# Value sums of an attention kernel: one block of 512 queries for each key tile, or two halves of 256 at two places

### What does this kernel compute?

```python
attn = jnp.einsum('bhnd,bhmd->bhnm', q * scale, k)   # 16 heads, 2048 queries, 1601 keys
attn = jax.nn.softmax(attn, axis=-1)
out = jnp.einsum('bhnm,bhmd->bhnd', attn, v)
...
x = x + out.transpose(0, 2, 1, 3).reshape(B, N, C) @ proj_w + proj_b
```

### What was edited?

The value sums of a key tile are issued as two halves of 256 queries. The first half stays behind the second score and its max product, the second half comes behind the third score and its max product, ahead of the fourth score. The third score so comes behind half of the value sums, where it came behind all of them. The wait for the exponentials stands ahead of the first half, and the signal that the value sums are done behind the second. VectorE's copy of the finished sums moves from place 3 of a key tile to place 4.

```diff
-            def weigh(u, kt):
+            def weigh(u, kt, half):
 
                 vb, g, r = u // G, u % G, rows(kt)
                 par = (KT * u + kt) % 2
-                pe.wait_ge(s_exp, exp_seen.next(4))
-                if kt == 0:
-                    osb_seen.next()
-                    if osb_seen.waits():
-                        pe.wait_ge(s_osb, osb_seen.now())
+                if half == 0:
+                    pe.wait_ge(s_exp, exp_seen.next(4))
+                    if kt == 0:
+                        osb_seen.next()
+                        if osb_seen.waits():
+                            pe.wait_ge(s_osb, osb_seen.now())
+
+                q0 = 256 * half
                 for j in range(4):
                     v0 = vb // QB * VLAY + kt * VROW + (4 * g + j) * (HD + 1)
-                    ins = pe.matmul(ps[32 * j:32 * j + 32, PVB, :], vv[0:r, v0:v0 + 32], probs[0:r, par, j, :],
-                                    start=(kt == 0), stop=(kt == KT - 1), tile_position=(0, 32 * j))
-                ins.then_inc(s_pv, 1)
+                    ins = pe.matmul(ps[32 * j:32 * j + 32, PVB, q0:q0 + 256], vv[0:r, v0:v0 + 32], probs[0:r, par, j, q0:q0 + 256],
+                                    start=(kt == 0 and half == 0), stop=(kt == KT - 1), tile_position=(0, 32 * j), skip_group_check=True)
+                if half == 1:
+                    ins.then_inc(s_pv, 1)
+
+            def weigh_before(u, kt, half):
+
+                if kt > 0:
+                    weigh(u, kt - 1, half)
+                elif u > 0:
+                    weigh(u - 1, KT - 1, half)
...
                     score(vb, g, kt, 1)
                     items(1)
-                    if kt > 0:
-                        if not more:
-                            score(vb, g, kt, 2)
-                        weigh(u, kt - 1)
-                    else:
-                        if u > 0:
-                            weigh(u - 1, KT - 1)
+                    weigh_before(u, kt, 0)
                     items(2)
-                    if kt == 0 or more:
-                        score(vb, g, kt, 2)
+                    score(vb, g, kt, 2)
                     items(3)
+                    weigh_before(u, kt, 1)
                     score(vb, g, kt, 3)
                     items(4)
...
-            weigh(NU - 1, KT - 1)
+            for half in range(2):
+                weigh(NU - 1, KT - 1, half)
...
                     for place in range(5):
-                        if place == 3:
+                        if place == 4:
                             if kt == 0 and u > 0:
                                 copy_attn()
```

### What did one profiled run look like?

How to read it: one execution, slowest core, us unless ns; L and a number is a source line. 1 busy time by engine, 2 the same in 40 slices (tenths; PEclk the granted TensorE clock), 3 DMA queues, 4 the chain that set the end, 5 groups by cost and what they waited for, 6 DMA issues and landing times.

```text
span 1751.4 us, 49490 instructions
## 1 busy us (share of the span) xinstructions
PE 1607.5 (92%) x21412; PEld 736.0 (42%) x21412; DVE 1250.0 (71%) x2768; ACT 1013.6 (58%) x1936; POOL 330.2 (19%) x625
## 2 busy tenths in 40 slices
PE   5699999999999999999999999999999952799997
PEld 2334344343434443444343434434443321466665
DVE  3298888888888888988888889898989317322211
ACT  3127777676777667766777677777767740122221
POOL 5002000220232014112201220032001010242432
PEclk8569999999999999999999999999999975799999
DMA  6940200020002002221210020002000022043531
GB/s 134 137 81 2 51 26 20 2 57 3 21 2 63 3 5 49 48 40 32 53 20 3 14 52 19 2 32 51 3 15 15 2 69 76 25 124 95 130 88 21
DMA packets 58898, 73.71 MB, mean 42 GB/s; under 512 B 8554, under 2 KB 51441, under 8 KB 58546
## 3 DMA queue, kind: packets, MB, share of 16 engines
q1 hardware_dynamic: 52536, 62.15, 15.4%
q0 software_dynamic: 6144, 8.39, 2.7%
HBM read 50.47 MB, written 19.66 MB: 40 GB/s over the span
## 4 chain that ended last, share of the span: by engine, by line
PE 82%; DVE 8%; ACT 3%; issue 3%; DMA 1%; POOL 1%; SPq 1%; POOLq 0%; DVEq 0%
PE ps L844 19%; PE ps L890 19%; PE ps L872 19%; PE ps L1102 6%; PE ps L1121 6%; PE ps L709 6%; DVE max_of_chunks L1408 5%; ACT probs_or_context L1206 3%; PE ps L729 1%; PE ps L750 1%; DMA query_stack<-max_rows 1%; PE ps L900 1%; SPq L427 1%; PE ps L907 1%; POOL x_normed L590 1%
## 5 line engine op out<-in xcount | busy, mean ns | idle before, releaser
L1408 DVE TENSOR_REDUCE max_of_chunks<-ps 128x1 f32<-128x401 f32 x2048 | 1047.5, 567 | 186.6 <-PE ps L844 172.3
L1206 ACT ACTIVATE probs_or_context<-ps 128x512 f32<-128x512 f32 (+1 forms) x1664 | 880.0, 597 | 369.3 <-PE ps L872 364.7
L844 PE MATMUL ps<-key_stack,query_stack 96*32 96x401 bf16 x8192 | 734.1, 344 | 24.7 <-issue 14.8
L872 PE MATMUL ps<-query_stack,key_stack 99*32 99x512 bf16 x6528 | 652.9, 382 | 15.1 <-ACT probs_or_context L1206 9.9
L890 PE MATMUL ps<-probs_or_context,values_and_ones 128*32 128x512 f32 (+1 forms) x3328 | 438.8, 599 | 0.9 <-ACT probs_or_context L1206 0.7
L844 PEld LDWEIGHTS ps<-key_stack,query_stack 96*32 96x32 bf16 x8192 | 227.4, 96 | 411.6 <-DVE max_of_chunks L1408 277.3
L872 PEld LDWEIGHTS ps<-query_stack,key_stack 99*32 99x32 bf16 x6528 | 186.0, 97 | 262.0 <-ACT probs_or_context L1206 102.6
L619 POOL TENSOR_TENSOR max_parts<-zero_column,max_work 128x16 bf16<-128x16 f32 x32 | 7.0, 218 | 861.0 <-DVE max_work L1414 861.0
L1102 PE MATMUL ps<-query_stack,key_stack 128*128 128x512 f32 x256 | 115.8, 607 | 0.7 <-ACT query_stack L1292 0.7
L1121 PE MATMUL ps<-key_stack 128*128 128x256 f32 x512 | 113.5, 380 | 0.0
L1297 ACT ACTIVATE key_stack<-ps,bias_columns 128x512 f32<-128x512 f32 x64 | 44.0, 687 | 119.0 <-PE ps L1102 119.0
(11 more groups left out here) (167 smaller groups left out, 797.5 us busy)
## 6 DMA issues: line engine op xcount, KB each, us to landing
key_stack<-in_L_ffn_W_dram SPq DMA_DIRECT2D x16, 1024.0 KB, 8.5
query_stack<-q_parts_scratch SPq DMA_DIRECT2D x48, 256.0 KB, 4.3
key_stack<-k_parts_scratch SPq DMA_DIRECT2D x48, 200.1 KB, 5.0
q_parts_scratch<-parts SPq DMA_DIRECT2D x24, 256.0 KB, 2.8
k_parts_scratch<-key_stack SPq DMA_DIRECT2D x2, 1200.8 KB, 11.2
k_parts_scratch<-parts SPq DMA_DIRECT2D x9, 256.0 KB, 3.0
out_dram<-x_resident SPq DMA_DIRECT2D x4, 512.0 KB, 3.1
normed_tokens_scratch<-x_normed SPq DMA_DIRECT2D x4, 512.0 KB, 4.2
```

The lines of the kernel that those rows point to most:

```text
L844: ins = pe.matmul(ps[c0:c0 + COLS, bank, 0:MC], Qs[0:MAXROW, q0 + c0:q0 + c0 + COLS], ks[0:MAXROW, h, m0:m0 + MC], start=True, stop=True, ...
L872: ins = pe.matmul(ps[c0:c1, SCB + bank, :], ks[0:ROWS, h, kt * P + c0:kt * P + c1], Qs[0:ROWS, q0:q0 + 512], start=True, stop=True, tile_p ...
L1206: act.activation(probs[0:r, par, j, :], ps[0:r, SCB + bank_of(4 * kt + j)[0], :], ACT.Exp, scale=SCALE).then_inc(s_exp, 1)
L1408: dve.tensor_reduce(mpart[:, u % 2, n // 4, n % 4:n % 4 + 1], ps[:, bank_of(n)[0], 0:MC], AX.X, ALU.max).then_inc(s_mx, 1)
```

### How long did it take before?

| | |
|---|---|
| time, median of 3 runs | 1748.39 us (1744.99 to 1754.63) |
| profiled execution: own time, span | 1753.15 us, 1751.4 us |
| granted TensorE clock, mean of the span | 0.947 |
| busy, share of the span: TensorE matmul, VectorE, ScalarE | 92%, 71%, 58% |
| chain that ended last, by engine | PE 82%, DVE 8%, ACT 3%, issue 3% |
| chain, by line: scores L872, max products L844, value sums L890 | 19%, 19%, 19% |
| chain, by line: row maxima L1408, exponentials L1206 | 5%, 3% |

### Did it help?

The edit saved 1.0% of the run time.

The changed kernel takes 1730.26 us (1727.84 to 1731.54, 4 runs) beside 1747.76 us for the kernel before: a ratio of 0.9897, with a 95% interval of 0.9881 to 0.9914, so 17.5 us or 1.0% faster. The profiled execution spans 1729.8 us, at a granted clock of 0.949 (before: 1751.4 us, 0.947).

What follows compares the result with a forecast made beforehand. TensorE was taken to set the key tiles' pace, with the exponentials' loop and VectorE's maxima about as long; 12 + 5 - 4 = 13 us gained, so 1736 us was predicted, between 1718 and 1753 us.

Steps and rivals of the forecast that it cites:

- clean key tiles: Key tiles without other work: at most some 0.05 us gained each, about 12 us over roughly 240 of 416.
- TensorE sum of 2.59 us: TensorE's time in a clean key tile: value sums 0.86, five max products 0.85 and four scores 0.88 us.
- The loop through the exponentials: ScalarE's exponentials between value sums: third score starts some 0.43 us earlier, so this loop falls below TensorE's sum.
- The supply of max products: TensorE's max products for VectorE: one supply gap of 0.86 us becomes two of 0.43 us; no separate gain given.
- VectorE's 2.65 us a tile: VectorE's five row maxima in a key tile, at 0.53 us each; predicted to stay.
- The start of a unit: Second score waits for the previous tile's last exponential: 0.15 us less there, 5 us over 32 units.
- The cost: Two more bf16/fp32 changes per tile and twice the weight loads: 0.01 us a tile, 4 us.

### Why was the prediction right, and for which reasons it was not?

- **The size.** The prediction said 1736 us, a gain of 12 us; measured are 1730.3 us and 17.5 us. The direction and the range were right. That the size came near is partly luck: the largest term of the sum was mostly not there, and the largest part of the measured gain was not in the sum.
- **The main cause.** VectorE takes the row maxima and all its other steps (dividing the attention, statistics, joining the maxima, the copy) in one order, and most of the others stand right behind the max product that comes after the third score. In the changed kernel that product comes 0.43 us earlier in its key tile, with the second half of the value sums behind it. VectorE so reaches its other steps earlier, and TensorE spends the time in which they run on value sums, not on max products that have no free bank. One swap shows that this place of the product carries the gain: with that max product moved behind the second half and all else as in the changed kernel, the time was 1745.7 us, a ratio of 0.9978 to the kernel before where the change has 0.9897. That is 14 of its 17.5 us (0.0081 times 1748). In the traces the key tiles with other work give 9.6 us of the gain, and with the swap they lose 5.3 us. These 5.3 us are harm of the swap itself: VectorE's steps are as late as before, and only half of the value sums covers them.
- **The step that failed: clean key tiles.** The prediction gave 12 us to some 240 clean tiles (in which VectorE has nothing but row maxima), at 0.05 us each, because it read one tile at 2.65 us against a TensorE sum of 2.59 us. That tile was the twelfth of its unit, a kind of which there are 31; they did get shorter, 2.65 to 2.57 us, 2.6 us in sum. The other clean tiles stood at 2.61 us already and went to 2.60 us: 1.5 us over 124 of them. So the term was 4.1 us over 155 clean tiles.
- **The loop through the exponentials** was read rightly, and it was at its limit: with the third score 0.2 us later than before (and both max products between the halves) clean tiles took 2.79 us and the kernel 1786 us. But it was at the same limit as TensorE's own sum, so relief of it alone frees little. In two kernels that differ in nothing but the third score's place, behind both halves or between them, the ratio to before went from 1.0003 to 0.9978, some 4 us (about 2 to 7). The earlier third score also makes room for the earlier max product.
- **The supply of max products** was named in the prediction and given no price. It treated VectorE's 2.65 us a tile as a floor that the change does not touch, and looked at no tile in which VectorE has other work. There the gain is uneven: 0.26 us in the fourth tile of a block's first unit (2.97 to 2.71 us, 7 tiles), 0.06 us on the mean of all 155 tiles with such work (9.6 us).
- **What matters is where the gap stands, not that it is halved.** With one max product between the halves, but the third score and the next max product behind both, the kernel took 1749.6 us, no gain. With the third score alone between the halves and both max products behind them it took 1785.7 us.
- **The start of a unit** was put at 5 us, 0.15 us for each, and gave 5.7 us in the traces, but only in part for the reason given. The second score's shorter wait for an exponential is some 2 us of it: the score starts 0.51 us behind the max product ahead of it in place of 0.58 us, 30 times. The rest came at the next max product, which starts 0.23 us behind that score in place of 0.35 us, and so it does with the move of VectorE's copy alone, which made these tiles 2.6 us shorter. The copy also has to move with the halves: put back, the kernel took 1738.5 us, as VectorE then waits at the copy for the second half (28 times, 7.3 us).
- **The cost** of the split was put at 4 us, and no run shows it: two halves in the place of the whole gave a ratio of 0.9998 (0.9987 to 1.0009).
- **Not VectorE's rate alone.** With maxima over half the scores in both kernels the change was still worth 16.6 us. The listed waits for max banks were nearly gone there (0.8 us); what got shorter were waits for results behind VectorE's other steps, such as the turn of normed tokens (5.0 to 1.9 us of shown idle time).

VectorE's strict order carries this. In the third tile of a block's second unit the division began only when the maxima ahead of it in its stream were done, and came 2.19 us behind the start of the value sums in place of 2.52 us once one of those products was earlier. The Trainium skill, TensorE: Matmul & The Clock Gate, section "Architectural detail: the array is 16× 32×32, not 1× 128×128", states that "ACT/DVE are strict FIFO"; the traces here agree.

What stays open: how the 9.6 us part between waits for max banks and waits for VectorE's other results. Of them 2.6 us are the turn of normed tokens waiting for the division (7.0 to 4.4 us of idle time), and 1.8 us the bank waits in the fourth tile of the first units; the rest is not divided, since short gaps hide under the modelled ends of matmuls. No run kept the product early and VectorE's other steps late, so the earlier steps and the shorter bursts of max products are not told apart either.

### What carries over to other kernels?

When several engines stand at about the same time a turn, the average turn tells little: look at the turns in which one of them has extra work, and place the other engine's long block (here half of the value sums) just where that work runs. A step in another engine's queue comes no earlier than what is ahead of it there, so moving one small product forward by 0.43 us let a step behind it start 0.33 us earlier here. A view that lists idle time from some length on can lose a wait that only got shorter. And check which turn one reads: a tile that is 0.04 us longer than its neighbours made the largest term of the prediction's sum.

### What did the runs show of the hardware that was not expected?

Halving the fp32 value sums from 512 to 256 columns doubles the records of their matmuls and weight loads (3328 to 6656 of each) and costs nothing that shows: a whole holds TensorE for 0.86 us, a half for 0.43 us, and clean tiles with the halves in one place take 2.618 us against 2.613 us. The loads run ahead, under the product before: in the changed kernel's tile shown above the second half's loads start at 922.03, together with a max product and 0.17 us ahead of their own matmuls. The Trainium skill, TensorE: Matmul & The Clock Gate, section "Step-by-step: what each phase is for", says that the engine pulls weight loads ahead of matmuls in flight, under conditions that it names; these rows and the measured ratio of 0.9998 agree with it.
